# Re-ordering VectorE's and ScalarE's side work between the score maxima of a fused attention, SSM and expert kernel

## The diff under test

On VectorE, operations change place in the program order; none is added or removed:

- the state sum (`states_in`) and the rests of q and k (`qk_rest`) go from between the two maxima of a step to behind both;
- the four routing pieces (`route_mix`) go from steps 6, 7, 12 and 15 to 9, 9, 13 and 21;
- the division of the first half of the heads goes from n = 12 to n = 11;
- the MLP sum (`sres`) goes from the end of a batch's body to behind the first pair of maxima in the next body.

On ScalarE, the squares and the scaling of the RMS norm go behind the evictions of q, k, v, the gate and h that stand in the same step.

```diff
--- before.py
+++ after.py
@@ -62,7 +62,8 @@
 AT_STATES, AT_H0, AT_Q, AT_K, AT_U, AT_V, AT_G, AT_C = 0, 2, 4, 6, 8, 10, 12, 14
 AT_CAST, AT_SQ, AT_RS, AT_NF = 4, 6, 8, 10
 AT_H2 = 5
-MIX = (6, 7, 12, 15)
+AT_SUM = 1
+MIX = (9, 9, 13, 21)
 
 
 def pair(n):
@@ -994,12 +995,6 @@
                     if nx2:
                         if n == AT_CAST:
                             cast_x(b + 2)
-                        if n in (AT_SQ, AT_SQ + 1):
-                            square(b + 2, 2 * (n - AT_SQ))
-                            square(b + 2, 2 * (n - AT_SQ) + 1)
-                        if n in (AT_NF, AT_NF + 1):
-                            norm_f(b + 2, 2 * (n - AT_NF))
-                            norm_f(b + 2, 2 * (n - AT_NF) + 1)
                         if n == AT_V:
                             v_in(b + 2)
                         if n == AT_G:
@@ -1010,6 +1005,12 @@
                             qk_in(b + 2, 0)
                         if n == AT_K:
                             qk_in(b + 2, 1)
+                        if n in (AT_SQ, AT_SQ + 1):
+                            square(b + 2, 2 * (n - AT_SQ))
+                            square(b + 2, 2 * (n - AT_SQ) + 1)
+                        if n in (AT_NF, AT_NF + 1):
+                            norm_f(b + 2, 2 * (n - AT_NF))
+                            norm_f(b + 2, 2 * (n - AT_NF) + 1)
                     if nxt and n == AT_C:
                         cT_in(b + 1)
                     if nxt and n == 1:
@@ -1274,6 +1275,12 @@
                     dve.wait_ge(*done(xn_copied, b))
                     nc.vector.tensor_tensor(s1[:], bank_t(7), xnr[:], ALU.add).then_inc(s1_ok.sem, 1)
 
+                def mlp_sum(m):
+                    dve.wait_ge(*done(w2_ps, m))
+                    dve.wait_ge(*done(x1b_ok, m))
+                    dve.wait_ge(*done(ob_ok, m - 1))
+                    nc.vector.tensor_tensor(sres[:], bank_t(6), x1b[:], ALU.add).then_inc(s_ok.sem, 1)
+
                 def clip(e):
 
                     dve.wait_ge(*done(lin_ok, b, e + 1))
@@ -1285,17 +1292,21 @@
                         if nxt and n < NCH:
                             maximum(b + 1, n, pr)
 
-                        if main and step == 2 * AT_STATES + 2:
+                        if has(b - 1) and step == AT_SUM:
+                            mlp_sum(b - 1)
+                        if main and step == 2 * AT_STATES + 3:
                             states_in()
                         if nx2:
-                            if step == 2 * AT_Q + 2:
+                            if step == 2 * AT_Q + 3:
                                 qk_rest(b + 2, 0)
-                            if step == 2 * AT_K + 2:
+                            if step == 2 * AT_K + 3:
                                 qk_rest(b + 2, 1)
                             if step == 2 * AT_U + 3:
                                 recur(b + 2)
-                        if nxt and step in MIX:
-                            route_mix(b + 1, MIX.index(step))
+                        if nxt:
+                            for part in range(len(MIX)):
+                                if step == MIX[part]:
+                                    route_mix(b + 1, part)
                     if nxt and n == NCH:
                         minus_maxima(b + 1)
                     if main and nx3 and n in (NCH - 4, NCH - 3):
@@ -1304,8 +1315,8 @@
                         norm_moments(b + 3)
                     if main and n == NCH + 3:
                         clip(0)
-                    if main and n in (NCH // 2 + 4, NCH + 4):
-                        s = int(n > NCH + 3)
+                    if main and n in (NCH // 2 + 3, NCH + 4):
+                        s = int(n > NCH)
                         dve.wait_ge(*done(ott_ps, b, s + 1))
                         if s == 0:
                             dve.wait_ge(*done(aoT_ps, b - 1))
@@ -1371,11 +1382,6 @@
                     dve.wait_ge(*done(cb_ok, b))
                     dve.wait_ge(*done(xc_copied, b))
                     nc.vector.tensor_tensor(z[:], xcr[:], cb[:], ALU.add).then_inc(z_ok.sem, 1)
-                if main:
-                    dve.wait_ge(*done(w2_ps, b))
-                    dve.wait_ge(*done(x1b_ok, b))
-                    dve.wait_ge(*done(ob_ok, b - 1))
-                    nc.vector.tensor_tensor(sres[:], bank_t(6), x1b[:], ALU.add).then_inc(s_ok.sem, 1)
 
             set_spare(dve, "dve_waited")
             prologue()
```

## The computation

```python
xn = layernorm(x)
# branch 1
h = layernorm(xn) * ln1_g + ln1_b
q, k, v = heads(h @ WQ + bQ), heads(h @ WK + bK), heads(h @ WV + bV)
scores = q @ k.T / sqrt(8)                      # causal, window of 128
attn_out = softmax(scores) @ v @ WO + bO
states[t] = A * states[t-1] + (h @ Bw)[t];  ssm_out = states @ Cw
g = sigmoid(h @ Wg + bg)
x1 = xn + g * attn_out + (1 - g) * ssm_out
s = x1 + gelu((layernorm(x1) * ln2_g + ln2_b) @ W1 + b1) @ W2 + b2
# branch 2
nf = bf16(rmsnorm(bf16(xn)) * norm_weight)
combine = top-2 softmax of (nf @ gate_weight.T + gate_bias)
p1 = nf @ mlp1[e] + bias;  g_ = min(p1[0::2], 7);  lin = clip(p1[1::2], -7, 7)
f = bf16(xn) + sum_e combine_e * ((g_ * sigmoid(1.702 g_) * (lin + 1)) @ mlp2[e] + bias)
out = x + s * silu(f)
```

## Baseline

| what | value |
| --- | --- |
| median of 3 runs | 993.21 us (992.58 to 993.78) |
| profiled execution | 991.49 us, span 989.8 us |
| TensorE matmul | busy 846.1 us, 85% |
| VectorE | busy 730.5 us, 74% |
| ScalarE | busy 721.3 us, 73% |
| GpSimd | busy 484.0 us, 49% |
| chain that ended last | PE 52%, DVE 20%, ACT 13%, issue 10% |

### Its profile

The page is one execution under the profiler, slowest core; times in us unless marked ns, Lnnn a source line. Parts: engine busy times, 40 slices in busy tenths (PEclk is TensorE's granted clock), DMA queues, the critical chain, the costliest instruction groups (busy, mean ns, idle before and its releaser), DMA issues.

```text
span 989.8 us, 37694 instructions
## 1 busy us (share of the span) xinstructions
PE 846.1 (85%) x15720; PEld 539.0 (54%) x15768; DVE 730.5 (74%) x1785; ACT 721.3 (73%) x1251; POOL 484.0 (49%) x786
## 2 busy tenths in 40 slices
PE   5658988889898898989889898988989888898987
PEld 2334655547465564746556474655646455564635
DVE  6667867768787776868778787777878677686625
ACT  5337777767787787868778787777878777776786
POOL 7417264462736537173553727356373644525162
PEclk9659999999999999999999999999999999999999
DMA  7922325152242514225261333416124251510101
GB/s 168 201 51 81 55 86 88 50 118 55 78 69 82 102 50 103 48 100 69 68 114 52 89 48 114 69 51 129 54 79 58 87 86 40 125 44 9 31 2 33
DMA packets 85597, 75.14 MB, mean 76 GB/s; under 512 B 9457, under 2 KB 79154, under 8 KB 85426
## 3 DMA queue, kind: packets, MB, share of 16 engines
q1 hardware_dynamic: 83346, 71.93, 32.7%
q10 hardware_dynamic: 2080, 0.79, 0.3%
HBM read 36.26 MB, written 30.15 MB: 67 GB/s over the span
## 4 chain that ended last, share of the span: by engine, by line
PE 52%; DVE 20%; ACT 13%; issue 10%; POOL 3%; DMA 2%; SPq 0%; POOLq 0%; ACTq 0%; DVEq 0%
PE ps L568 8%; PE ps L510 6%; PE ps L833 5%; PE ps L796 5%; DVE mx L1211 4%; PE ps L785 3%; PE ps L499 3%; DVE gc L1328 2%; PE ps L587 2%; DVE act_t L1348 2%; ACT lin L1023 2%; PE ps L726 2%; PE ps L582 2%; ACT ga L1027 2%; PE ps L802 2%
## 5 line engine op out<-in xcount | busy, mean ns | idle before, releaser
L1211 DVE TENSOR_REDUCE mx<-ps 128x2 f32<-128x320 f32 (+1 forms) x512 | 223.0, 466 | 125.1 <-PE ps L525 124.2
L993 ACT ACTIVATE pt<-ps 128x1024 f32<-128x1024 f32 (+1 forms) x256 | 233.6, 916 | 100.0 <-PE ps L499 99.7
L1472 POOL TENSOR_SCALAR_AFFINE_SELECT pt<-pt 128x512 f32<-128x512 f32 x256 | 162.5, 635 | 202.4 <-ACT pt L993 201.5
L510 PE MATMUL ps<-kd,qz 48*32 48x160 bf16 (+1 forms) x4096 | 146.5, 236 | 52.0 <-DVE mx L1211 42.7
L499 PE MATMUL ps<-qz,kd 51*32 51x256 bf16 (+1 forms) x4096 | 160.5, 261 | 1.4 <-ACT pt L993 1.0
L510 PEld LDWEIGHTS ps<-kd,qz 48*32 48x32 bf16 x4096 | 75.3, 91 | 157.2 <-issue 56.8
L785 PEld LDWEIGHTS ps<-m,act_t 128*128 128x128 f32 x1024 | 126.8, 191 | 47.7 <-DVE act_t L1348 36.2
L785 PE MATMUL ps<-m,act_t 128*128 128x128 f32 x1024 | 143.3, 283 | 10.7 <-DVE act_t L1348 8.8
L568 PE MATMUL ps<-pt,va 128*32 128x256 f32 (+1 forms) x2048 | 147.7, 364 | 2.1 <-POOL pt L1475 1.2
L1475 POOL TENSOR_SCALAR_AFFINE_SELECT pt<-pt 128x512 f32<-128x512 f32 x192 | 121.8, 635 | 0.0
L1023 ACT ACTIVATE lin<-ps,mbias 128x512 f32<-128x512 f32 x128 | 87.2, 682 | 36.7 <-DVE act_t L1348 18.9
(11 more groups left out here) (187 smaller groups left out, 1627.6 us busy)
## 6 DMA issues: line engine op xcount, KB each, us to landing
qz<-qk_parts SPq DMA_DIRECT2D x32, 384.0 KB, 6.3
kd<-qk_parts SPq DMA_DIRECT2D x32, 384.0 KB, 10.1
qk_parts<-qp SPq DMA_DIRECT2D x16, 384.0 KB, 2.6
qk_parts<-kp SPq DMA_DIRECT2D x16, 384.0 KB, 2.4
xl<-L_attn_x SPq DMA_DIRECT2D x16, 256.0 KB, 3.6
qk_parts<-qp SPq DMA_DIRECT2D x16, 256.0 KB, 3.0
qk_parts<-kp SPq DMA_DIRECT2D x16, 256.0 KB, 2.8
xnr<-xn SPq DMA_DIRECT2D x16, 256.0 KB, 2.6
```

Of the source, the lines that this page charges most:

```text
L510: nc.tensor.matmul(ps[QG * c:QG * (c + 1), 4 + par, w * pr:w * (pr + 1)], qz[q][rows, 2 * g + pr, P * i + QG * c:P * i + QG * (c + 1)], kd ...
L993: nc.scalar.activation(to, src, ACT.Exp, scale=SCALE).then_inc(exp_ok.sem, 1)
L1211: nc.vector.tensor_reduce(mx[:, i, HG * g + pr:HG * (g + 1):2], src, AX.X, ALU.max).then_inc(mx_ok.sem, 1)
L1472: sel1 = nc.gpsimd.affine_select(out=pt[:, s, :, 0:P], in_=pt[:, s, :, 0:P], compare_op=ALU.is_ge, fill=0.0, base=0, pattern=[[0, HG], [1, ...
```

## Forecast, written ahead of the run

The prediction took TensorE to set the score phase's pace. About 16 us from the division's wait and 20 us from the other waits, 36 us off 993.2, gave 957 us, range 938 to 978 us.

## Measured

The edit saved 4.8% of the run time.

The changed kernel takes 946.14 us (median of 4 runs, 943.35 to 946.94) against 993.39 us for the kernel before: a ratio of 0.952, 95% interval 0.9499 to 0.9542, or 47 us less. The forecast was 957 us, range 938 to 978.

What follows compares the result with a forecast made beforehand.

Steps and rivals of the forecast that it cites:

- TensorE sets the pace, and VectorE and ScalarE idle for it: Score phase: TensorE is the limit; VectorE idles 124.2 us ahead of the maxima, ScalarE 99.7 us ahead of the exponentials.
- The division one step earlier ends ahead of the gate projection: Score phase: moving the division removes TensorE's 1.37 us wait at the gate projection; about 85% of 18.8 us, 16 us.
- A little under half of TensorE's waits for maxima, 20 us: Score phase: of TensorE's 42.7 us of waits for maxima, 85 times, a little under half, 20 us, would be gained.
- the discount: Score phase: not all 61.5 us comes out, since VectorE takes maxima late after n = 11 and ScalarE nears TensorE's pace.
- all of it would be 61.5 us: Score phase: removing all TensorE's waits for maxima and for the division would give 42.7 + 18.8 = 61.5 us.
- The prediction gave the third routing piece a wait: Score phase: the third routing piece, like the state sum, stands between two maxima and makes TensorE wait; no separate size given.
- What stands between the two maxima of a step delays TensorE: Score phase: work there delays the second maximum; TensorE loses 0.49 us to the state sum, 0.55 us to q's rest.
- The MLP sum and ScalarE's re-ordering count as nothing: Moving the MLP sum and re-ordering ScalarE's work were counted as no gain or loss.
- The way to a slower kernel: Score phase: lumps behind the maxima pairs cost 0.5 us in three places a batch, 1,000 us; slower by over 0.2%: 0.04.
- the other reason for the discount (maxima taken late behind the division): Score phase, n = 11: VectorE waits for TensorE's transposes before the division and takes the next maxima late; no separate size.

## Afterwards

### Why the prediction was right, and where its terms were off

The main cause: TensorE paces the score phase, and the new order of VectorE's work takes away waits of TensorE for VectorE. Its wait for row maxima fell from 42.7 to 11.5 us and its wait for the division ahead of the gate projection from 18.8 us to none, 50.0 us in all, with the same instructions and nearly the same busy time (846.1 and 844.1 us). A new wait of 3.6 us, for the state sum, stands against it. The kernel became 47 us faster (993.39 to 946.14 us, ratio 0.952, 0.9499 to 0.9542). The score phase of a batch shrank from a mean of 33.4 to 30.0 us, and the expert phase stayed at 25.07.

- **TensorE sets the pace, and VectorE and ScalarE idle for it: right.** TensorE is busy 89% of the shorter span, and ScalarE's idle time ahead of its exponentials fell from 99.7 to 56.6 us without growing into a limit. The Trainium skill, Perfetto Trace Analysis, section Optimization Strategy, says to look for the gaps on the engine that limits and for what releases them. The trace agrees: the two kinds of gaps on TensorE shrank by 50.0 us, and 47 were gained.
- **The division one step earlier ends ahead of the gate projection: right, its size too small.** I took 85% of 18.8 us, 16 us. With the division alone put back, the wait of 1.37 us in 14 batches returned and the kernel took 965.47 us: 18 us by the ratios, so nearly all of the wait was worth its time.
- **A little under half of TensorE's waits for maxima, 20 us: too small.** Those waits fell by 31.2 us, and the gain less the division's 18 us is 29. One reason given for the discount was that ScalarE would come near TensorE's pace and take waits of its own. It did not: TensorE's weight loads waited 26.0 us for ScalarE's exponentials after the change, and 33.6 us before, by this row of the kernel before:

```profile
PEld ps L510 <- ACT pt L993: 33.6, 51, 0.8
```

- **That all of it would be 61.5 us: too large, for another reason.** Each batch of the kernel before had five waits for maxima. Two were among the rows read for the prediction (0.49 us for the state sum, 0.55 us for the rest of q). These are the other three of the same batch:

```profile
480.10 0.25 PE L510 MATMUL ps<-kd,qz 48*32 48x160 bf16 x4 [0.53 <-DVE mx L1211]
483.91 0.24 PE L510 MATMUL ps<-kd,qz 48*32 48x128 bf16 x4 [0.49 <-DVE mx L1211]
491.85 0.24 PE L510 MATMUL ps<-kd,qz 48*32 48x128 bf16 x4 [0.64 <-DVE mx L1211]
```

  The second is the first routing piece's and the third is the rest of k's. The first, of 0.53 us, comes from nothing that was moved and is still there in the changed kernel. The prediction gave the third routing piece a wait as well; the timeline shows none for it. The new wait of 0.28 us a batch for the state sum was not foreseen either.
- **What stands between the two maxima of a step delays TensorE: right for three operations, too general as a rule.** With the state sum and the rests of q and k put back between the maxima, three waits of 0.49 to 0.60 us a batch returned and the kernel took 964.50 us. With the routing pieces between the maxima, but in the steps where TensorE makes the projections of q, k and v of 1.1 us and more, it took 949.10 us, hardly more than the changed kernel. Once the pieces are in those steps, it makes no difference clear of the noise whether they stand between the maxima or behind both.
- **Not foreseen: the parts are not independent.** Moved alone in the kernel before, the routing pieces gained 10 us (984.19 us). Put back alone into the changed kernel they cost 17 us (963.98 us), and the trace shows why in part: the last piece then met the moved rest of k in one step, 2.2 us of VectorE's work before the next maxima, and TensorE waited 0.46 us for them. A cast in the piece had also grown to 1.02 us there, from 0.20 us in a batch of the changed kernel. Over the run TensorE's wait for maxima was 8.4 us longer, half of the 17; the other half is not explained.
- **The MLP sum and ScalarE's re-ordering count as nothing: right, within the noise.** With both put back the kernel took 948.67 us, ratio 0.9538 (0.9516 to 0.9559), whose interval overlaps the changed kernel's.
- **The way to a slower kernel, and the other reason for the discount (maxima taken late behind the division), did not come about.** The division waits 0.42 us for TensorE's transposes and delays the maxima of n = 12, but the gate projection of 1.2 us covers that, and TensorE's next scores start without a wait.

What stays open: in the changed kernel the score phases vary from 29.4 to 30.9 us a batch, and in one long batch TensorE stood 0.90 us without a wait that the profile shows. If every batch were as short as the shortest, another half microsecond a batch would be gained.

### What to carry to other kernels

Where a result passes through a single buffer between two engines that each work in program order, list for each step what the pacing engine does before it needs the buffer again, and put the other engine's side work into the steps where that list is longest. Here waits on the engine that paces the stretch, while the other engines idled for it, were worth nearly their full length: 18.5 us of waiting for the division cost 18 us. So a discount needs a row that shows another engine's limit. Test the parts both ways, alone in the old kernel and left out of the new one: the 10 and 17 us here differ, as far as the traces show, because one operation had moved into another's step.

### What the runs showed of the hardware

The same tiny VectorE operation took from 0.17 us (at 897.24 us in the kernel before) to 1.02 us, and the long ones lie beside an operation of GpSimd. The cast of 32 elements per partition (`cp<-cr`) in the kernel before, and GpSimd's split of q beside it:

```profile
491.72 0.91 DVE L1145 CAST cp<-cr 128x32 bf16<-128x32 f32 x1
```

```profile
491.43 1.16 POOL L1432 TENSOR_TENSOR qp<-qr,qp 128x512 bf16<-128x512 f32 x1
```

The cast ends at 492.63, as GpSimd's operation does at 492.59. In the changed kernel the same cast, in another step, started at 473.85, only 0.17 us before a GpSimd operation ended at 474.02, and took 0.20 us. With the routing pieces put back to their old steps, the cast of 1.02 us at 422.13 again ended with a GpSimd operation of 1.16 us that had started at 421.95. VectorE's busy time fell from 730.5 to 718.8 us with the same instructions, though it rose to 727.9 and 729.4 us when the routing pieces, or the state sum and the rests of q and k, were put back. The Trainium skill, SBUF — State Buffer, section Who interferes with whom, says that VectorE shares a pair of ports with GpSimd, that some of its casts take them, and that whichever starts first makes the other wait for the whole instruction. The ends above agree with that. How much of the 47 us comes from the shorter operations was not measured apart. What they gave would show as shorter waits of TensorE, which are counted above already.
